# A graph-attention and mixture-of-experts kernel: score broadcasts copied in smaller banks, half of the first mask on VectorE, the second graph's features placed behind the first turns, and products with zeros on TensorE

## The diff under test

The broadcast of the first graph's scores is signalled and copied per bank of two heads instead of four. The first half of the first mask is computed on VectorE, between two halves of the first bend. The second graph's features follow the first turn, and the column sums of the second layer follow the second. ScalarE takes the second mask's statistics after the first exponent and feature copy. The first division comes after the bend of that step. TensorE multiplies a tile of zeros, into a bank that is free then: eight products at the very start, two after the first column sums, and four in each of the first 19 steps.

```diff
+PAIR_HEADS = 2
+WIDE_BANKS = HEADS // PAIR_HEADS
+IDLE_FIRST, IDLE_EACH = 8, 4
...
             def make_mask(n, c):
                 pool.wait_ge(inv_ready, n + 1)
-                for half in range(HV):
+                first = 1 if n == 0 else 0
+                for half in range(first, HV):
                     pool.tensor_scalar(mask[n][:, half, :], ...).then_inc(mask_step, 1)
-                pool.wait_ge(mask_step, HV * (n + 1))
-                pool.tensor_scalar(mask[n], mask[n], 1.0, MASK, ...).then_inc(mask_ready, 1)
+                pool.wait_ge(mask_step, HV * (n + 1) - 1)
+                pool.tensor_scalar(mask[n][:, first:, :], mask[n][:, first:, :], 1.0, MASK, ...).then_inc(mask_ready, 1)
...
-            def first_wide(quad):
+            def first_wide(b):
                 v, w, wa = feature_sources(0)[0]
-                for i in range(QUAD):
-                    a = T_AT + quad * KINDS * QUAD + i
-                    mm = pe.matmul(ps_wide[quad][:, i * N:(i + 1) * N], wa[:, a:a + 1].to_broadcast([F_IN, P]), v, ...)
+                quad, i = b * PAIR_HEADS // QUAD, b * PAIR_HEADS % QUAD
+                for h in range(i, i + PAIR_HEADS):
+                    a = T_AT + quad * KINDS * QUAD + h
+                    mm = pe.matmul(ps_wide[quad][:, h * N:(h + 1) * N], wa[:, a:a + 1].to_broadcast([F_IN, P]), v, ...)
                 mm.then_inc(wide_ready, 1)
+
+            def idle_products(count):
+                for _ in range(count):
+                    pe.matmul(ps_c[:, 0, 0:P], x_norm_t[0][:, 0, 0:P], x_norm_t[0][:, 1, 0:P], start=True, stop=True)
...
+            pe.wait_ge(zeros_ready, 1)
+            idle_products(IDLE_FIRST)
             pe.wait_ge(ident_ready, 1)
             pe.wait_ge(ld_first, 16)
             sum_columns(0)
+            idle_products(2)
             sources_ready(0)
             pe.wait_ge(wa_ready, 1)
             first_wide(0)
             nodes(0)
-            first_wide(1)
+            for b in range(1, WIDE_BANKS):
+                first_wide(b)
             nodes(1)
             pe.wait_ge(ld_w0, 16)
             features(0)
-            pe.wait_ge(ld_w1_t, 16)
-            sum_columns(1)
-            features(1)
             for w in range(ALL_UNITS):
...
                 turn(w)
+                if w == 0:
+                    features(1)
...
                 if w > 0:
                     weigh(w - 1)
+                if w == 1:
+                    pe.wait_ge(ld_w1_t, 16)
+                    sum_columns(1)
...
                 if u == 3:
                     spread_inverse(L)
+                if w < FIRST_FILL - 1:
+                    idle_products(IDLE_EACH)
...
             copy_first_wide(0)          # ScalarE
             copy_nodes(0)
-            mask_stats(1)
-            copy_first_wide(1)
+            for b in range(1, WIDE_BANKS):
+                copy_first_wide(b)
             copy_nodes(1)
             exponent(0)
             copy_features(0)
+            mask_stats(1)
             for w in range(ALL_UNITS):
...
-                if w == 0:
+                if w == 1:
                     copy_features(1)
...
+            def first_mask_half():      # VectorE
+                dve.wait_ge(inv_ready, 1)
+                v = mask[0][:, 0, :]
+                link(dve.tensor_scalar(v, x_in[0][:, 0, :], stats[0][:, 0, 6:7], stats[0][:, 0, 7:8], ALU.subtract, ALU.mult))
+                link(dve.tensor_scalar(v, v, 1.0, MASK, ALU.subtract, ALU.mult))
...
+            dve.memset(x_norm_t[0], 0.0).then_inc(zeros_ready, 1)
             weigh_columns(0)
             first_mask_stats()
-            bend(0)
+            bend(0, range(PAIR_HEADS))
+            first_mask_half()
+            bend(0, range(PAIR_HEADS, QUAD))
             mask_max(0)
             bend(1)
             mask_max(1)
-            weigh_columns(1)
             bend(2)
             mask_max(2)
             for w in range(ALL_UNITS):
...
-                if u == 0 and L > 0:
+                if u == 0 and L > 1:
                     divide(L - 1)
                 if w + 3 < ALL_UNITS:
                     bend(w + 3)
+                if w == UNITS:
+                    divide(0)
...
                     mask_max(w + 3)
+                if w == 1:
+                    weigh_columns(1)
```

More of the change, by code:

```diff
@@ L250, in build @@
         wide_ready, wide_copied = sem("wide_ready"), sem("wide_copied")
+        zeros_ready = sem("zeros_ready")
         nodes_ready, t_copied, s_copied = sem("nodes_ready"), sem("t_copied"), sem("s_copied")
@@ L469, in make_mask @@
                 pool.wait_ge(inv_ready, n + 1)
-                for half in range(HV):
+                first = 1 if n == 0 else 0
+                for half in range(first, HV):
                     pool.tensor_scalar(mask[n][:, half, :], x_in[n][:, half, :], stats[c][:, half, 6:7], stats[c][:, half, 7:8],
                                        ALU.subtract, ALU.mult).then_inc(mask_step, 1)
-                pool.wait_ge(mask_step, HV * (n + 1))
-                pool.tensor_scalar(mask[n], mask[n], 1.0, MASK, ALU.subtract, ALU.mult).then_inc(mask_ready, 1)
+                pool.wait_ge(mask_step, HV * (n + 1) - 1)
+                pool.tensor_scalar(mask[n][:, first:, :], mask[n][:, first:, :], 1.0, MASK, ALU.subtract, ALU.mult).then_inc(mask_ready, 1)
             for n in range(B):
@@ L547, in sum_columns @@
                 mm.then_inc(wa_summed, 1)
-            def first_wide(quad):
+            def first_wide(b):
                 v, w, wa = feature_sources(0)[0]
-                for i in range(QUAD):
-                    a = T_AT + quad * KINDS * QUAD + i
-                    mm = pe.matmul(ps_wide[quad][:, i * N:(i + 1) * N], wa[:, a:a + 1].to_broadcast([F_IN, P]), v, start=True, stop=True)
+                quad, i = b * PAIR_HEADS // QUAD, b * PAIR_HEADS % QUAD
+                for h in range(i, i + PAIR_HEADS):
+                    a = T_AT + quad * KINDS * QUAD + h
+                    mm = pe.matmul(ps_wide[quad][:, h * N:(h + 1) * N], wa[:, a:a + 1].to_broadcast([F_IN, P]), v, start=True, stop=True)
                 mm.then_inc(wide_ready, 1)
+            def idle_products(count):
+                for _ in range(count):
+                    pe.matmul(ps_c[:, 0, 0:P], x_norm_t[0][:, 0, 0:P], x_norm_t[0][:, 1, 0:P], start=True, stop=True)
             def features(L):
@@ L574, in turn @@
                 if w == 0:
-                    pe.wait_ge(wide_copied, QUADS)
+                    pe.wait_ge(wide_copied, WIDE_BANKS)
                 else:
@@ L871, in mask_stats, with copy_first_wide @@
                 ins.then_inc(squares_ready, 1)
[L873 to L876, removed]
+            def copy_first_wide(b):
+                quad, i = b * PAIR_HEADS // QUAD, b * PAIR_HEADS % QUAD
+                cols = slice(i * N, (i + PAIR_HEADS) * N)
+                act.wait_ge(wide_ready, b + 1)
+                act.activation(t_wide[0][:, KINDS * quad, cols], ps_wide[quad][:, cols], ACT.Copy)
+                act.activation(t_wide[0][:, KINDS * quad + 1, cols], ps_wide[quad][:, cols], ACT.Copy, scale=LEAK).then_inc(wide_copied, 1)
             def copy_nodes(L):
@@ L1070, in first_mask_stats, with bend @@
                 row_stats(x_in[0], 0, 1)
-            def bend(w):
+            def first_mask_half():
[3 more added lines that the diff above has]
+                link(dve.tensor_scalar(v, v, 1.0, MASK, ALU.subtract, ALU.mult))
+            def bend(w, heads=range(QUAD)):
                 L, u = w // UNITS, w % UNITS
@@ L1079, in bend @@
                     dve.wait_ge(s_copied, L + 1)
-                if L == 0:
-                    dve.wait_ge(wide_copied, quad + 1)
-                else:
+                if L > 0:
                     dve.wait_ge(ld_t[c][quad], 16 * ((L + 1) // PAIR if c else L // PAIR))
-                for i in range(QUAD):
+                for i in heads:
                     h = quad * QUAD + i
+                    if L == 0 and i % PAIR_HEADS == 0:
+                        dve.wait_ge(wide_copied, h // PAIR_HEADS + 1)
                     ins = dve.scalar_tensor_tensor(out=logits[:, w % AHEAD, i * N:(i + 1) * N],
@@ L1089, in bend @@
                                                    in1=t_wide[c][:, KINDS * quad + 1, i * N:(i + 1) * N], op0=ALU.add, op1=ALU.max)
-                ins.then_inc(bent_ready, 1)
+                if i == QUAD - 1:
+                    ins.then_inc(bent_ready, 1)
             def mask_max(w):
@@ L1095, in mask_max @@
                 n, layer = ORDER[L]
-                if u == 0 and layer == 0:
+                if u == (2 if n == 0 else 0) and layer == 0:
                     dve.wait_ge(mask_ready, n + 1)
```

## What the kernel has to compute

```python
def gat_layer(x, adj, W, a_self, a_neigh, b):
    feat = jnp.einsum('nf,hfo->hno', x, W)
    attn_self = jnp.einsum('hno,ho->hn', feat, a_self)
    attn_neigh = jnp.einsum('hno,ho->hn', feat, a_neigh)
    e = attn_self[:, :, None] + attn_neigh[:, None, :]
    e = jax.nn.leaky_relu(e, LRELU_ALPHA)
    e = e + MASK_VAL * (1.0 - adj)[None, :, :]
    alpha = jax.nn.softmax(e, axis=-1)
    out = jnp.einsum('hnm,hmo->hno', alpha, feat) + b[:, None, :]
    out = jnp.transpose(out, (1, 0, 2)).reshape(out.shape[1], -1)
    return jax.nn.elu(out)
...
x = x + jnp.tanh(g_xattn[0]) * _L0_xattn_ref(ctx_512, _layernorm(x, axis=-1), ...)
# experts: 8 routed (top 2 of each token) and 2 shared, hidden size 640
x = x + jnp.tanh(g_ffn[0]) * _L0_ffn_ref(_layernorm(x, axis=-1), ...)
```

## Where the time went without the edit

| | before |
|---|---|
| time, median of 3 | 406.56 us |
| time of the profiled execution | 405.61 us |
| its span | 403.8 us |
| TensorE busy | 364.5 us (90%) |
| VectorE busy | 251.8 us (62%) |
| ScalarE busy | 217.9 us (54%) |
| GpSimd busy | 83.2 us (21%) |
| mean granted clock of TensorE | 0.982 |

### Profiler output for the unedited kernel

How to read it: one execution, slowest core, us unless ns; L and a number is a source line. 1 busy time by engine, 2 the same in 40 slices (tenths; PEclk the granted TensorE clock), 3 DMA queues, 4 the chain that set the end, 5 groups by cost and what they waited for, 6 DMA issues and landing times.

```text
span 403.8 us, 8136 instructions
## 1 busy us (share of the span) xinstructions
PE 364.5 (90%) x2668; PEld 319.1 (79%) x2669; DVE 251.8 (62%) x831; ACT 217.9 (54%) x512; POOL 83.2 (21%) x93
## 2 busy tenths in 40 slices
PE   6985874775999899999999999999999999999991
PEld 5663553554888788788888889999999999999980
DVE  1896999999877987882665424445444444444430
ACT  3879999896858648421111246454545555454310
POOL 7705140001000010107142000222213131313131
PEclk9999899899999999999999999999999999999997
DMA  6149498625004000099888221323232323332121
GB/s 183 47 183 391 210 296 316 265 83 211 0 32 183 0 2 28 0 354 419 339 335 291 37 43 36 39 41 41 41 41 40 39 40 40 45 43 27 23 25 14
DMA packets 30499, 48.69 MB, mean 121 GB/s; under 512 B 18640, under 2 KB 27008, under 8 KB 27520
## 3 DMA queue, kind: packets, MB, share of 16 engines
q1 hardware_dynamic: 25152, 41.92, 29.9%
q0 software_dynamic: 4080, 5.18, 8.1%
q10 hardware_dynamic: 1232, 1.15, 0.9%
HBM read 39.46 MB, written 8.77 MB: 119 GB/s over the span
## 4 chain that ended last, share of the span: by engine, by line
PE 79%; DVE 12%; ACT 4%; issue 2%; DMA 1%; POOL 0%; DVEq 0%; POOLq 0%
PE ps_c L797 20%; PE ps_o L815 12%; PE ps_c L662 12%; PE ps_pt L669 6%; PE ps_n L797 5%; PE ps_pt L579 5%; DVE weights L1086 5%; PE ps_n L662 4%; DVE weights L1102 3%; PE ps_o L594 3%; PE ps_f L568 2%; PE ps_n L669 2%; ACT weights L895 2%; ACT weights L901 1%; PE ps_n L536 1%
## 5 line engine op out<-in xcount | busy, mean ns | idle before, releaser
L797 PE MATMUL ps_c<-tile_t,weights 128*128 128x128 f32 x736 | 89.5, 275 | 0.0
L797 PEld LDWEIGHTS ps_c<-tile_t,weights 128*128 128x128 f32 x736 | 87.5, 192 | 1.2
L1152 DVE SCALAR_TENSOR_TENSOR gate_silu<-gate_tanh,ps_c 128x256 f32<-128x256 f32 x76 | 31.9, 420 | 81.9 <-ACT gate_tanh L999 66.9
L492 POOL DMA_INDIRECT out<-y_sb,tile_in x23 | 35.7, 1554 | 146.7 <-DVE y_sb L1340 146.7
L895 ACT ACTIVATE weights<-weights 128x256 f32<-128x256 f32 x128 | 63.1, 498 | 1.1 <-DVE weights L1102 1.0
L662 PE MATMUL ps_c<-x_norm_t,weights 128*128 128x256 f32 x240 | 56.6, 383 | 1.3 <-DVE hidden L1155 1.3
L1004 ACT ACTIVATE weights<-weights 128x2560 f32 x23 | 53.6, 2337 | 7.4 <-issue 7.4
L1086 DVE SCALAR_TENSOR_TENSOR weights<-weights 128x256 f32<-128x256 f32 x128 | 53.5, 480 | 5.6 <-ACT weights L882 4.5
L579 PE MATMUL ps_pt<-ident,weights 128*128 128x128 f32 x256 | 37.2, 293 | 20.2 <-ACT weights L901 20.2
L815 PE MATMUL ps_o<-weights,hidden 128*128 x230 | 53.6, 380 | 0.6 <-DVE hidden L1155 0.6
L579 PEld LDWEIGHTS ps_pt<-ident,weights 128*128 128x128 f32 x256 | 31.5, 152 | 26.3 <-issue 25.5
(11 more groups left out here) (183 smaller groups left out, 456.8 us busy)
## 6 DMA issues: line engine op xcount, KB each, us to landing
weights<-w_routed SPq DMA_DIRECT2D x8, 1920.0 KB, 14.4
weights<-t_rows SPq DMA_DIRECT2D x14, 1024.0 KB, 5.6
weights<-w_shared SPq DMA_DIRECT2D x1, 3840.0 KB, 15.5
tile_in<-slots SPq DMA_DIRECT2D x92, 32.0 KB, 1.8
slots<-pad_row SPq DMA_DIRECT2D x1, 1188.0 KB, 11.4
slots<-pad_row SPq DMA_DIRECT2D x8, 132.0 KB, 2.9
weights<-x SPq DMA_DIRECT2D x2, 256.0 KB, 3.1
x_in<-x SPq DMA_DIRECT2D x2, 256.0 KB, 4.3
```

Of the source, the lines that this page charges most:

```text
L492: pool.indirect_dma_start(out=out, out_offset=bass.IndirectOffsetOnAxis(ap=tile_in[:, slot, ID_COL:ID_COL + 1].bitcast(U32), axis=0), in_= ...
L797: mm = pe.matmul(ps_chunk[c][:, part * cw + i * P:part * cw + (i + 1) * P], ring[r % RING][:, a:a + P], tile_t[:, r % 2, k, :], start=(k = ...
```

## On the chip

Change in run time: -0.88%.

The changed kernel took 403.74 us, the median of 12 runs; the kernel before took 407.14 us in the 12 runs beside them. The ratio is 0.9912, 95% interval 0.9883 to 0.9941: faster by 0.88%, about 3.6 us. The medians are over all executions, while the ratios leave out those that took over 1.5% longer than the fastest of the same kernel (two of the change's, one of those of the kernel before), so a ratio is not the quotient of two medians.

What follows compares the result with a forecast made beforehand. TensorE at its slower rate was taken to bound the kernel to about 29 us, then VectorE and ScalarE, from about 105 us TensorE again. Gains 3.2 + 0.7 + 2.2 - 0.6 = 5.5 us gave 401.1 us, range 398.0 to 405.0.

Steps and rivals of the forecast that it cites:

- The slow rate holds up the opening, and zero products end it: Opening: eight first zero products cost some 3.8 us, TensorE fast from about 6 us, first exponent near 12.3 us, 2 us earlier.
- 3.2 us of lead at the fifth exponent: Opening, up to the fifth exponent (32.8 us before): faster TensorE and new order gain 3.2 us, despite second mask's statistics on ScalarE.
- 0.7 us from the division moved behind a bend: First division: moved, it fills some of VectorE's 3.07 us of idleness; only 0.7 us gained, as ScalarE is full there.
- 2.2 us from two later falls of the clock: At 72 and 100 us, TensorE on the chain: zero products in each step may prevent half clock, 2.2 us together.
- 0.6 us for products in the way: Cost set against the gains: products that delay a turn, and VectorE's wait for the second layer's column sums, 0.6 us.
- The worth of the products in the steps: Four zero products per step (1 us fast) may prevent the later clock falls: 2.2 us together, against 0.6 us of cost.
- The other side: Rate stays low until 29 us, opening begins 2 us later, early steps carry 1.9 us of slow products: about 409.5 us; slower 0.11.

## Review

### Why the prediction was right or wrong

Forecast was 401.1 us, in a range of 398.0 to 405.0 us, with 0.85 for faster. Measured were 403.74 us and a gain of 3.6 us where 5.5 us were forecast. The direction and the kind of gain were right. Of the terms of the sum, the lead of the opening and the division came smaller than forecast, the two later falls brought next to nothing, the cost of the products was set too low, and the products in the steps did another job than the sum gave them.

**The main cause.** The products with zeros made the gain, by holding TensorE at its fast rate; the smaller banks, the mask on VectorE and the new order did not make it by themselves. Whether the products need them was not tested with the full set of products. With every zero product taken out and all else kept, the ratio to the kernel before was 1.0008 (0.9976 to 1.0041), against 0.9912 for the change. And the gain was there in full only with the products in three places at once, at the opening, in steps 0 to 2 and in steps 3 to 18:

| zero products | ratio to before | 95% interval |
|---|---|---|
| none | 1.0008 | 0.9976 to 1.0041 |
| opening | 1.0018 | 0.9993 to 1.0043 |
| steps 0 to 18 | 0.9971 | 0.9941 to 1.0001 |
| opening, steps 0 to 2 | 1.0015 | 0.9980 to 1.0049 |
| opening, steps 3 to 18 | 1.0020 | 0.9990 to 1.0049 |
| opening, steps 0 to 18 (the change) | 0.9912 | 0.9883 to 0.9941 |

The ten products of the opening, put into the kernel before with nothing else changed, brought nothing either: ratio 1.0032 (0.9992 to 1.0071).

The traces show where each part acts, by the length of three stretches that end at ScalarE's fourth copy of turned scores and at VectorE's fourth and sixth division:

| kernel | opening, us | middle, us | next 2 divisions, us | slow in the last two, us |
|---|---|---|---|---|
| before | 34.74 | 49.77 | 44.15 | 10.5 |
| no zero products | 35.67 | 50.56 | 46.25 | 24.3 |
| steps 0 to 18 | 37.09 | 49.53 | 42.71 | 0 |
| opening, steps 3 to 18 | 34.42 | 49.52 | 48.68 | 13.6 |
| ten more before the first turn | 34.52 | 49.52 | 42.70 | 0 |
| the change | 32.29 | 49.51 | 44.27 | 3.5 |

(The last column is twice the length times what the granted clock lacks to 1.00.) Of the 2.8 us between the two profiles, 2.45 us lie in the opening, and only the change has them: the opening's products bring the fast rate early, and those of steps 0 to 2 bring it back after a relapse.

**The slow rate holds up the opening, and zero products end it: right.** TensorE was to be fast from about 6 us and was so from 5.6 us. A bank of two heads was broadcast in 1.13 us, and the first exponent began at 12.73 us, forecast at 12.3 us, where it had been 14.35 us.

**3.2 us of lead at the fifth exponent: mis-sized.** It was 2.46 us (32.78 to 30.32 us). The forecast had TensorE fast to the end once it was fast. But it waited 2.51 us for the first exponent, the granted clock fell to half at 15.6 us and came back at 22.4 us, and the second turn (eight transposes), which is on the chain that ended last, took 1.94 us instead of some 1.07 us. Those 0.87 us are of the size of the missing 0.74 us. More products are no simple cure: with ten in that wait the second turn took 1.07 us, but the clock fell at 22.3 us instead, and the opening ended at 34.52 us, not 32.29 us.

**0.7 us from the division moved behind a bend: about half of it came.** At the second division the lead was 2.84 us (53.83 to 50.99 us), 0.38 us more than at the fifth exponent. VectorE's wait of 3.07 us before the first division went, but the chain of the change runs over ScalarE from 32.3 to 49.1 us, which was full, as the prediction said.

**2.2 us from two later falls of the clock, less 0.6 us for products in the way: failed in these two profiles.** The fall at 72 us did go, and so did one at 44.5 us that the sum did not name and that lay where VectorE was the chain. But the stretch in which they lay became only 0.26 us shorter. It took 49.51 to 49.53 us in all four kernels that were profiled with products in steps 3 to 18, so TensorE's rate does not set it there. The chain of the change runs over ScalarE up to 49.1 us and, from 51.0 to 78.7 us, over VectorE but for one stay on TensorE of 3.0 us; at 72 us it is on VectorE's bends and masks, where it was on TensorE before. The 0.6 us for products in the way was too little: two runs of zero products, of 0.89 us each, now stand on the chain in this stretch (at 64.1 and 79.4 us), and one of 0.99 us in the opening. The fall near 100 us stayed. The products end with step 18, and just after them TensorE waits 3.25 us for VectorE; the clock fell at 97.5 us.

**The worth of the products in the steps: under-rated.** The sum made them a side gain of 1.6 us on top of the opening. With only those from step 3 on taken away, the gain was gone: 407.86 us, ratio 1.0015, at a mean granted clock of 0.937 to 0.958 where the change has 0.967 to 0.983. One reason for the low price is that the profile of before, from which the sum took two short falls, was a lucky one. Its mean clock was 0.982; the median of 31 other executions was 0.969, which is 25 us at half rate against 14.5 us. So part of the 3.6 us measured is gain that the sum did not count, and the time came nearer to the forecast by it. Without any zero product the middle took 50.56 us and the next stretch 46.25 us, with 24.3 us at half rate.

**The other side** had the rate stay low to 29 us, for 409.5 us. It did not come in the profiled execution of the change. One of its 12 executions took 409.2 us at a mean granted clock of 0.995, a value like those of the kernel without the opening's products (0.991 to 0.995 in nine of ten), where the rate is low at first and the column reads 1.00 all the same. No trace of that execution was kept, so this is not shown. In two other kernels with the opening's products, the profiled executions did start slow: the first bank took 2.07 us. In part it came, too, where the opening's products were left out: steps 0 to 18 alone made the opening 2.35 us longer than before, and ScalarE waited 3.73 us for a third turn behind slow products.

**What stays open.** How long the slow stretch near 98 us lasts decides up to 6 us (42.70 to 48.68 us between the fourth and the sixth division) and is not explained. It lasted 3.5 us in the change and 13.6 us with the same instructions some 2 us later, and it was absent in two kernels that waited just as long. So part of each ratio in the first table may be owed to where this stretch happened to lie, rather than to the products that were removed: had the kernel without products in steps 0 to 2 spent the change's 44.27 us there, its span would have been 403.5 us, not 407.9 us, which still leaves the 2.13 us lost in its opening. For the kernels with the opening's products alone and with those of steps 0 to 2 besides, no usual execution was profiled, so where they lose the gain is not shown. A kernel with four products in step 19 as well was not tried, and neither was the kernel before with all the products of the change, which would tell what the new order adds.

### What to carry to other kernels

Read TensorE's rate from the duration of like instructions (here eight transposes in 1.97 or in 1.04 us), at the start above all, since the clock's column read 1.00 while they were slow. Filler products pay where TensorE is on the chain or soon will be, and groups of them cannot be priced one by one: here one group left out took most or all of the gain, and ten more products in another wait added nothing. They also stand on the chain themselves, 0.89 us for each run of four. Take more than one execution before pricing a fall of the clock, and price it by the engine that ends that stretch.

### What the runs showed of the hardware

- In the kernel before, TensorE was busy almost without a pause from 4.2 to 21.5 us, and the transposes behind that still took 1.97 us. Its work up to the first transposes, at 19.5 us, was products of 64 rows and of 16 columns. Eight products over 128 rows and 128 columns, 3.78 us of them, were followed by the fast rate at once in four of six profiled kernels that have them. In the kernel before with ten such products, the granted clock fell at 13.4 us in the midst of the small work, without a wait ahead of it.
- The rise is not certain. In the profiled executions of the kernel with products at the opening only and of the one with those of steps 0 to 2 besides (413.45 and 412.75 us, among the longest of their kernels), the same eight products came at 1.5 us, and the first bank still took 2.07 us where it took 1.13 us in the change. The Trainium skill, page "TensorE: Matmul & The Clock Gate", section "What's actually happening", says that the window over which the hardware watches activity is free-running and does not start with the kernel. These executions agree with that; no run here shows the window itself.
- A wait alone does not decide a fall either. Ahead of the inverse of the fifth layer's sums, TensorE waited 3.25 us in the change and 3.27 us in the kernel with products in the steps only. The clock fell in the first and not in the second. In the kernel without products in steps 0 to 2 the same wait ended at 98.95 us, 2.15 us later than in the change (96.80 us), yet the clock fell at nearly the same time: at 97.8 us, in the change at 97.5 us.
- A microsecond at half clock costs little where VectorE and ScalarE set the pace and much where TensorE does. The middle lost 1.04 us to 14.2 us at half clock when it had no zero products (50.56 against 49.52 us). Between the fourth and the sixth division 5.98 us were lost to 13.6 us (48.68 against 42.70 us, both with products).
